# Unused products of constants on TensorE at the end of a delta-rule and mixture kernel

### Which function is being tuned?

```python
x = x + _layernorm(_L0_attn_ref(_layernorm(x), W_qkvz, W_ba, conv_w, dt_bias, A_log, norm_w, W_out))
x = x + _layernorm(_L0_ffn_ref(_layernorm(x), sw1, sb1, sw2, sb2, rw1, rb1, rw2, rb2, router_w, router_b))

# _L0_attn_ref: x is (4, 256, 256), 16 key heads, 32 value heads of 128
q, k, v, z, b, a = split(x @ W_qkvz.T, x @ W_ba.T)
q, k, v = silu(causal_conv4(q, k, v))
beta, g = sigmoid(b), -exp(A_log) * softplus(a + dt_bias)
core = chunk_gated_delta_rule(q, k, v, g, beta)     # (I + M)^-1 per chunk, state carried along
h = norm_w * rms_norm(core) * silu(z)
out = h.reshape(B, S, 32 * 128) @ W_out.T

# _L0_ffn_ref: 2 shared and 32 routed experts, 256 -> 176 -> 256, top 6 of 32
probs = softmax(flat @ router_w + router_b)
out = mean_over_shared(expert(flat)) + sum_over_top6(gate * expert(flat))
```

### What does the change do?

On TensorE it adds eight steps `warm` to the sequence, among the last steps of the last pair, each with two products of 512 columns of the constant `eye`. Before the wait for the second layer norm it adds 16 more such products. All write to a `fill` bank, and nothing reads them. The places of the other steps are newly drawn up too, those of the first pairs included.

```diff
+WARM_COLS = 1024
+WARM_BEFORE_MOE = 16
...
-    ("eye", 1): (9, 18, 264, 401, 555, 640, 785, 895), ("tap3", "k"): (10, 48, 175, 245, 413, 549, 676, 810),
...
-    ("evict2", "v1"): (17, 64, 200, 273, 435, 574, 694, 839), ("gate", 0): (19,),
...
-    ("ss", 0): (271, 430, 575, 695, 822, 942, 1008, 1024), ("ln", 0): (282, 438, 580, 700, 827, 945, 1010, 1026),
...
-    ("proj", 0): (297, 466, 607, 741, 844, 970, 1020, 1030), ("proj2", 0): (302, 472, 626, 750, 848, 975, 1025, 1031),
-    ("acc", 0): (307, 486, 631, 758, 881, 1006, 1028, 1032), ("owts", 0): (334, 478, 740, 757, 855, 979),
...
+    ("gate", 0): (9,), ("fill2", "v0"): (10, 45, 174, 240, 412, 553, 672, 813),
...
+    ("o", 0): (243, 415, 538, 677, 800, 918, 994, 1017), ("o2", 0): (250, 419, 543, 681, 804, 927, 999, 1019),
...
+    ("hz", 0): (264, 430, 554, 688, 816, 935, 1003, 1025), ("ss", 0): (271, 435, 575, 695, 825, 946, 1007, 1028),
...
+    ("ht", 0): (291, 451, 590, 722, 837, 956, 1014, 1035), ("proj", 0): (297, 468, 603, 739, 849, 968, 1020, 1036),
+    ("proj2", 0): (302, 475, 620, 749, 857, 973, 1029, 1037), ("acc", 0): (308, 483, 631, 757, 874, 989, 1033, 1040),
+    ("owts", 0): (309, 484, 626, 756, 863, 980), ("warm", 0): (1022,), ("warm", 1): (1026,), ("warm", 2): (1027,),
+    ("warm", 3): (1030,), ("warm", 7): (1032,), ("warm", 6): (1034,), ("warm", 4): (1038,), ("warm", 5): (1039,),
...
+            def idle_products(count):
+                for _ in range(count):
+                    nc.tensor.matmul(FB[0][:, 0:4 * P], eye[:, 0], eye[:, 0:4].rearrange("p m i -> p (m i)"), start=True, stop=True)
+
+            def keep_busy(p, _):
+
+                need(pe, s_tap, NP - 1, 24, 24)
+                need(pe, s_z, NP - 1, 1, 1)
+                need(pe, s_rsl, NP - 1, 1, 1)
+                need(pe, s_vt, NP - 1, 2, 2)
+                idle_products(WARM_COLS // (4 * P))
+
-            run({"gate": gate, "fill": fill, ...
+            run({"warm": keep_busy, "gate": gate, "fill": fill, ...
...
+            idle_products(WARM_BEFORE_MOE * 512 // (4 * P))
             pe.wait_ge(s_ed, ED_LN)
             for k in range(KT):
                 mm = nc.tensor.transpose(FB[0][:, k * P:(k + 1) * P], xn2[:, k * P:(k + 1) * P], ident)
```

More of the change, by code:

```diff
@@ L68 @@
 PLACES = {
[10 rows of a table removed]
-    ("fill", "q"): (22, 60, 201, 277, 439, 578, 704, 835), ("gate", 1): (23,), ("gate", 2): (24,),
[7 rows of a table removed]
[L87 to L90, removed]
@@ L91 @@
-    ("kk", 0): (68, 124, 285, 371, 499, 637, 763, 893), ("rows", 0): (70, 187, 294, 372, 517, 681),
-    ("exp", 0): (74, 115, 274, 292, 520, 655, 778, 904), ("fill", "vt0"): (77, 89, 335, 377, 488, 630, 771, 935),
-    ("mask", 0): (81, 128, 293, 379, 510, 643, 773, 900), ("fill", "vt1"): (82, 92, 338, 381, 493, 634, 774, 984),
[40 rows of a table removed]
-    ("acc", 0): (307, 486, 631, 758, 881, 1006, 1028, 1032), ("owts", 0): (334, 478, 740, 757, 855, 979),
[15 rows of a table added]
+    ("eye", 0): (33, 99, 267, 389, 458, 642, 728, 799), ("gate", 3): (34,),
@@ new lines @@
+    ("evict2", "v1"): (35, 64, 203, 278, 436, 574, 694, 843), ("evict", "q"): (36, 68, 214, 298, 450, 587, 710, 848),
+    ("evict2", "q"): (37, 69, 215, 305, 452, 589, 711, 854), ("siluh", 0): (38, 78, 220, 312, 457, 599, 725, 862),
+    ("silu", 0): (39, 87, 222, 314, 464, 604, 730, 866), ("silu", 1): (40, 92, 234, 335, 479, 616, 734, 875),
+    ("cap", 0): (50, 74, 156, 244, 377, 504, 617, 784), ("evict", "kn"): (51, 105, 257, 345, 481, 618, 745, 884),
+    ("fill", "kn"): (53, 98, 255, 342, 485, 615, 744, 879), ("exb", 0): (56, 112, 294, 362, 369, 640, 760, 803),
@@ new lines @@
+    ("cap", 1): (57, 103, 232, 262, 482, 514, 653, 798), ("nexp", 0): (58, 118, 273, 355, 492, 624, 753, 892),
+    ("norm", 0): (65, 121, 277, 359, 496, 630, 758, 897), ("rows", 0): (66, 143, 299, 367, 494, 644),
+    ("norm", 1): (70, 123, 283, 370, 499, 634, 761, 900), ("kk", 0): (71, 125, 287, 374, 502, 635, 764, 902),
+    ("exp", 0): (72, 115, 268, 290, 518, 632, 763, 894), ("fill", "vt0"): (77, 89, 334, 382, 491, 625, 769, 889),
+    ("mask", 0): (81, 132, 293, 381, 513, 646, 770, 905), ("fill", "vt1"): (82, 93, 360, 384, 507, 629, 773, 936),
@@ new lines @@
+    ("cross", 0): (83, 135, 303, 386, 516, 648, 775, 907), ("nt", 0): (84, 150, 316, 385, 526, 649, 783, 909),
+    ("evict", "vt0"): (85, 94, 338, 388, 522, 637, 778, 921), ("kk", 1): (86, 139, 311, 390, 519, 652, 781, 908),
+    ("evict", "vt1"): (88, 97, 373, 401, 524, 655, 782, 939), ("mask", 1): (91, 147, 319, 398, 529, 658, 787, 913),
[32 rows of a table added]
+    ("sqr", 0): (254, 424, 547, 684, 809, 931, 1002, 1021), ("hsum", 0): (258, 427, 551, 687, 812, 934, 1004, 1024),
[4 rows of a table added]
+    ("owts", 0): (309, 484, 626, 756, 863, 980), ("warm", 0): (1022,), ("warm", 1): (1026,), ("warm", 2): (1027,),
@@ L694, in project_heads @@
                 return mm
-            run({"gate": gate, "fill": fill, "fill2": fill_rest, "kk": kk, "x": x_, "w": w_, "y0": first_guess, "y1": product, "y2": correction,
+            def idle_products(count):
[7 more added lines that the diff above has]
+                idle_products(WARM_COLS // (4 * P))
+            run({"warm": keep_busy, "gate": gate, "fill": fill, "fill2": fill_rest, "kk": kk, "x": x_, "w": w_, "y0": first_guess, "y1": product, "y2": correction,
                  "p": carried, "o": outputs, "o2": outputs_rest, "ss": square_sums, "proj": project, "proj2": project_rest})
+            idle_products(WARM_BEFORE_MOE * 512 // (4 * P))
             pe.wait_ge(s_ed, ED_LN)
```

### What does the profiler show before the change?

One profiled execution on the slowest core, in us unless ns is written; L12 is line 12 of the kernel. 1 busy time (PEld: TensorE's weight loads), 2 busy tenths in 40 slices (PEclk: granted clock), 3 DMA queues, 4 the chain that ended last, 5 costly groups with the idle time before them and its releaser, 6 DMA issues. The chain is left out here.

```text
span 323.5 us, 6960 instructions; the slowest of 8 cores (316.5 to 323.5 us)
## 1 busy us (share of the span) xinstructions
PE 269.7 (83%) x2589; PEld 224.7 (69%) x2589; DVE 211.9 (66%) x468; ACT 183.2 (57%) x343; POOL 156.6 (48%) x176
## 2 busy tenths in 40 slices
PE   1545868778999899999989999997896763999994
PEld 0344646767867787888778778885785442999883
DVE  2046665689989789779969969987763224235701
ACT  2024679667798858956777887597544451222000
POOL 1010667565989516799896639567581210000000
PEclk9997699999999999999999999999999796799998
DMA  6770510782002920460070169120008960061000
GB/s 163 209 249 28 196 64 4 294 293 67 2 0 68 353 73 0 155 265 8 0 294 4 65 186 346 72 67 2 3 1 264 333 233 0 0 257 40 2 0 16
DMA packets 8697, 37.83 MB, mean 117 GB/s; under 512 B 2132, under 2 KB 3416, under 8 KB 7128
## 3 DMA queue, kind: packets, MB, share of 16 engines
q1 hardware_dynamic: 8664, 37.39, 33.9%
HBM read 37.20 MB, written 0.18 MB: 116 GB/s over the span
## 5 line engine op out<-in xcount | busy, mean ns | idle before, releaser
L522 PE MATMUL fill<-xT,wt 128*128 128x256 f32 (+2 forms) x384 | 80.6, 356 | 10.9 <-DVE sil L1018 7.0
L522 PEld LDWEIGHTS fill<-xT,wt 128*128 128x128 f32 x384 | 62.8, 203 | 20.7 <-DVE sil L1018 9.7
L1018 DVE SCALAR_TENSOR_TENSOR sil<-fill,cw,sil 128x255 f32<-128x255 f32 (+1 forms) x144 | 58.4, 470 | 17.0 <-ACT sil L784 16.7
L1271 POOL TENSOR_SCALAR ex<-grow,scal 128x128 f32<-128x128 f32 x64 | 48.5, 773 | 0.3 <-DMA grow<-rowsc 0.3
L1061 DVE CAST_PREDICATED t<-levm,x_bank 128x512 f16<-128x512 uint8 x48 | 34.0, 708 | 21.0 <-PE x_bank L597 18.5
L784 ACT ACTIVATE sil<-fill,cw 128x256 f32<-128x256 f32 x48 | 20.2, 471 | 32.5 <-PE fill L522 32.3
L880 ACT ACTIVATE x<-x_bank 128x512 f16<-128x512 f32 x40 | 23.8, 595 | 20.1 <-PE x_bank L575 19.9
L1072 DVE CAST_PREDICATED u<-levm,wt_bank 128x512 f16<-128x512 uint8 x48 | 33.7, 702 | 0.9 <-PE wt_bank L604 0.8
L575 PEld LDWEIGHTS x_bank<-t,n 128*128 128x128 f16 x384 | 16.6, 98 | 11.6 <-DVE t L1061 8.0
L575 PE MATMUL x_bank<-t,n 128*128 128x64 f16 x384 | 19.2, 193 | 5.2 <-DVE t L1061 5.2
L1307 POOL TENSOR_TENSOR qx<-cross,exb 128x512 f32<-128x512 f32 x16 | 20.7, 1302 | 0.0
(11 more groups left out here) (185 smaller groups left out, 615.6 us busy)
## 6 DMA issues: line engine op xcount, KB each, us to landing
wt<-wqkvz SPq DMA_DIRECT2D x7, 1536.0 KB, 7.8
w1s<-w SPq DMA_DIRECT2D x7, 768.0 KB, 9.9
wo<-wout SPq DMA_DIRECT2D x8, 512.0 KB, 9.6
grow<-rowsc SPq DMA_DIRECT2D x8, 512.0 KB, 4.2
wt<-w SPq DMA_DIRECT2D x1, 3072.0 KB, 15.5
wt<-wqkvz SPq DMA_DIRECT2D x2, 768.0 KB, 10.1
sil<-w SPq DMA_DIRECT2D x1, 1536.0 KB, 17.7
vtok<-w SPq DMA_DIRECT2D x1, 1024.0 KB, 7.2
```

The source lines that it names most:

```text
L522: mm = nc.tensor.matmul(dst[:, at_col:at_col + TOK - first], w[:, s, kt, c * HD:(c + 1) * HD], xT[:, kt, first:TOK], start=(kt == 0), stop ...
L1018: nc.vector.scalar_tensor_tensor(out=dst, in0=src, scalar=c, in1=dst, op0=ALU.mult, op1=ALU.add).then_inc(s_tap, 1)
L1271: ins = nc.gpsimd.tensor_scalar(ex[:, p % 2, s, v, c], grow[:, p % 2, s, v, c], scal[:, C_G, h, c:c + 1], 0.0, ALU.subtract, ALU.min)
```

### What were the times without the change?

| | |
|---|---|
| median of the timed runs | 324.04 us |
| profiled execution, its own time | 325.34 us |
| its span on the slowest core, core 1 | 323.5 us |
| spans of the eight cores, 0 to 7 | 316.6, 323.5, 316.5, 320.6, 317.6, 322.3, 321.2, 319.5 us |
| their mean granted TensorE clock | 0.978, 0.959, 0.978, 0.967, 0.978, 0.962, 0.953, 0.973 |
| busy on core 1 | TensorE (PE) 83%, VectorE (DVE) 66%, ScalarE (ACT) 57%, GpSimd (POOL) 48% |
| PE idle on core 1 before the last pair's square sums (L678), at 261.99 us | 1.23 us |
| PE idle before the last pair's projection (L692), at 265.38 us | 1.40 us |
| PE idle before the transposes of the normed tokens (L702), at 271.87 us | 4.50 us |

### Did it help?

The edit saved 2.4% of the run time.

The changed kernel takes 316.16 us, where the kernel before takes 323.91 (medians of four runs each). The ratio is 0.9755, with an interval of 0.9733 to 0.9778: about 7.75 us, 2.4%, are gone. In some executions the cores of one die or of both run at a lower granted clock and the time is some per cent longer; such executions (one of the four of the change, 337.86 us, among them) are left out of every ratio here and of the times that the experiments compare.

A forecast was written before the change was run, and what follows sets the result against it. The prediction took the slowest core as bound by a chain through TensorE and by its clock. Gains of 2.9 and some 0.7 us, together 3.6, against about 0.1 of delay, gave 320.6 us, range 318.6 to 323.0.

The forecast's parts named there:

- Clock in the gap: Behind the last projection: products hold the clock; 28 hidden products give back 2.9 us, transposes and router 0.7, together 3.6.
- "nearly 3" for core 5: Core 5, also computing at 0.50 behind the norms' gap, should gain nearly 3 us.
- its way to slower: Clock falls at 269.8 us anyway, about nine products remain at twice 0.22 us, transposes 1.9 us late: 326 us; slower 0.10.
- Cost of the products: Last pair and norms' gap: 0.22 us a product, mostly fitting gaps of 1.23, 1.40 and 4.50; chain delayed about 0.1.
- New order at the head: First pairs: the rearranged order may move a microsecond either way.
- the gates' step: First pairs: the gates' earlier first step, example of reordering that may move a microsecond either way.
- The slowest core: Other cores lose clock in the same gap and gain too, so core 1 remains about the last.

### Why was the prediction right about the products and wrong about the new order?

**The main cause.** The 7.75 us are two gains of similar size, and only one of them was forecast. The unused products keep TensorE's clock up behind the last projection: with all of them added and the order left as it was, the kernel took 321.77 us against 325.26 on the same chip, a ratio of 0.9893 or about 3.5 us. The rest, some 4.3 us, is the newly drawn up order: with the new order and no unused product the ratio was 0.9818, 1.8%, though from two runs and with an interval of 0.4 to 3.2%. At the head its effect can be had in the old order by moving one VectorE step, so that it no longer waits for a transfer; behind the head the new order gives 1.8 us more.

**Clock in the gap: right.** The prediction said that the clock fell because TensorE stood still for 4.50 us, that products of constants would hold it, and that the transposes, the router and the first 28 hidden products would give back 3.6 us. They gave back 0.25 + 0.43 + 2.80 = 3.48 us. The granted clock was 1.00 through the gap in every profile with the products, and on the slowest core of the new order without them it was 0.50 behind it, where the 28 hidden products took 5.92 us instead of 3.21. Over all cores these took 3.21 us in each of the four profiles with the unused products, and 4.42 to 6.01 in the kernel before and in the new order without them. The 3.48 us are thus the gain of the core on which the clock came back latest. The prediction's "nearly 3" for core 5 was somewhat high: its stretch from the last residual to the end went from 66.5 to 64.0 us. It also put the fall of the clock at 269.8 us, where 0.90 over 268 to 270 us gives 269.6, which bears on its way to slower alone. The Trainium skill says on its page "TensorE: Matmul & The Clock Gate", section "What's actually happening", that "the default state is throttled, and activity releases the throttle"; the trace agrees, with 0.50 behind the idle gap and 1.00 behind the products. It did not matter that nobody read these products: 32 real ones ran in 3.57 us, the figure of full clock, behind them.

**Cost of the products: right.** The forecast of about 0.1 us of delay came from 0.22 us a product and gaps of 1.23, 1.40 and 4.50 us. The first six stand on the chain now, since the square sums behind them start with no gap left, but the last twenty took 4.48 us and were over before the transposes' input was ready: TensorE still waited 0.18 us for it. From the start of the last residual to that of the transposes the chain takes 15.84 us with the products and without (256.03 to 271.87 before, 250.39 to 266.23 after), so no delay is seen.

**New order at the head: the step that failed.** The prediction held that "the rearranged order in the first pairs, such as the gates' earlier first step, may move a microsecond either way", and put nothing for it into the sum. This term was mis-sized: the order is worth some 4.3 us of the 7.75, and 3.6 us at the head of the slowest core alone, where VectorE's residual of the first pair, the milestone for the end of the head, came at 75.8 us before and at 72.2 after. Its example, the gates' step, was not needed for that, as the run with only the copy moved shows below. Before, VectorE's copy of the identities stood between the taps of the first pair's convolution and waited up to 3.28 us for a small transfer of constants that these taps did not need. VectorE takes its steps in order, so the taps behind it waited too, and on core 1 TensorE idled 4.07 us for them. The Trainium skill, page "Perfetto Trace Analysis", section "Tensor Engine Instruction (MATMUL, LD_WEIGHTS)", calls VectorE's queue strict FIFO; the trace agrees, with the next tap starting at 22.35 us, right behind a copy that started at 22.00. With the copy alone moved to a later place in the old order, the first residual of all cores came between 70.1 and 72.1 us, against 71.4 to 77.2 before. With the copy moved and the products added, and all other places as before, the kernel took 318.29 us against 324.40, a ratio of 0.9807, and the first residuals came between 70.7 and 72.1 us; with the products alone the ratio was 0.9893 and the latest first residual came at 76.4 us. The copy's wait is thus worth about 0.9%, some 2.8 us, in the old order; the two ratios are from two chips, and their intervals together allow anything from nothing to 1.7%, so it is the residuals that show the effect. In the new order it seems to be worth less: with the copy put back there, the kernel took 317.23 us against 325.26, a ratio of 0.9752 (0.9651 to 0.9853) like the change itself, and the latest first residual came 1.8 us later than in the change. The new order does not owe its head to the copy's place alone; what else in it helps was not shown.

**New order in the later pairs: not forecast.** From the first to the last of the sixteen residuals, two for each pair, the slowest core took 180.2 us before and 178.2 after. Each of these two had a short fall of the clock in it (0.57 over 252 to 256 us before, 0.65 over 240 to 244 after). On core 0, which had none, it was 250.2 - 71.6 = 178.6 against 248.6 - 71.8 = 176.8, so the order gives 1.8 us:

```profile
L1083 DVE TENSOR_TENSOR rr<-vtok,r_bank x16: 661/678/689, 71.6 to 250.2; 128x512 f16<-128x512 f32 x16
```

```profile
L1100 DVE TENSOR_TENSOR rr<-vtok,r_bank x16: 659/678/689, 71.8 to 248.6; 128x512 f16<-128x512 f32 x16
```

It follows the order, and neither the products nor the copy: the least of the eight cores is 178.6 us in each of the four profiles with the old order and 176.8 in each of the three with the new one. It wasn't traced to one wait and stays open.

**The slowest core.** The prediction expected core 1 to stay about the last, since all cores would gain alike. In the profiled run after, core 1 is the fastest at 312.4 us. What had made it slow was above all its head, with the first residual at 75.8 us where the earliest core had 71.4, then the fall of the clock at 252 us and the late return of the clock behind the two norms; and the eight spans, 316.5 to 323.5 us before, lie within 312.4 to 314.4 now.

### What carries over to other kernels?

Where a dense stage follows a gap of an idle TensorE, price the gap by what runs slowly behind it, and fill it with products that end just before the real work is ready; here twenty products of 4.48 us in a gap of 4.50 cost nothing that could be seen. When a change also draws up a new order, read the order as a change of its own: look for steps that stand early in an in-order engine's list and wait for a transfer, and compare that wait on all cores, for the time is that of the slowest core. A range for such a change has to hold the order's part too.

### What did the runs show of the hardware?

- The same small transfer of constants let the copy start at 18.63 us on core 6 and at 22.00 on core 1 of one run, and the wait for it ranged from 0.80 to 3.28 us.
- Where the wait at the head was long, TensorE also had the lower clock for longer. Over 18 to 42 us the granted clock before was 0.79 on cores 1, 3, 5 and 7, which waited 2.50 to 3.28 us, and 0.86 on the other four, which waited 0.80 to 1.54. After the change, with no such wait, it was 0.93 on five cores and 0.86 on three, so the clock falls there without the wait too.
- The clock can fall in a sparse stretch with no long gap in it, on some cores and not on others of one run: in the kernel before, the two passes of the square sums (L678) of the last pair but one took 2.02 us in core 1's timeline at 252.69, against 1.08 us in core 0's at 248.43. The longest idle time of TensorE in core 1's timeline from 242 us to there is 0.90 us. The unused products stand behind this stretch and don't touch it.
